# The order of GpSimd's low halves within a slot, in two attention layers on one core

**Profile.** The page is one execution under the profiler, slowest core; times in us unless marked ns, Lnnn a source line. Parts: engine busy times, 40 slices in busy tenths (PEclk is TensorE's granted clock), DMA queues, the critical chain, the costliest instruction groups (busy, mean ns, idle before and its releaser), DMA issues.

```text
span 2767.7 us, 60044 instructions
## 1 busy us (share of the span) xinstructions
PE 2582.0 (93%) x24704; PEld 1591.8 (58%) x24704; DVE 1849.7 (67%) x3456; ACT 1835.9 (66%) x2585; POOL 1238.5 (45%) x891
## 2 busy tenths in 40 slices
PE   8788899999999899999999999998999999999798
PEld 5455454665556565566546655565545665466446
DVE  4587577775767667675777757676676756776424
ACT  3766777666876678666876668766786667866341
POOL 3503664156622665235642566226652366414330
PEclk9988899999999999999999999999999999999899
DMA  6978897879778987788877897788967898778603
GB/s 197 177 147 179 159 188 142 157 150 195 144 149 158 176 182 139 138 171 170 174 143 153 155 195 145 151 155 172 180 137 139 165 175 176 140 126 158 153 16 77
DMA packets 1324529, 429.28 MB, mean 155 GB/s; under 512 B 1249120, under 2 KB 1297632, under 8 KB 1320800
## 3 DMA queue, kind: packets, MB, share of 16 engines
q1 hardware_dynamic: 1321616, 420.20, 77.5%
q10 hardware_dynamic: 2640, 5.24, 0.5%
HBM read 99.51 MB, written 23.07 MB: 44 GB/s over the span
## 4 chain that ended last, share of the span: by engine, by line
PE 67%; DVE 14%; DMA 7%; ACT 6%; issue 4%; POOL 3%; SPq 0%; ACTq 0%; DVEq 0%
PE work L664 37%; PE work L747 10%; PE scores L699 8%; PE scores L664 8%; DMA probs_t<-probs_hl 6%; DVE small L1033 5%; DVE probs_hl L1055 3%; ACT probs L894 2%; ACT probs_hl L908 2%; DVE work L1095 1%; PE work L853 1%; PE work L721 1%; DVE small L1038 1%; POOL g L1368 1%; ACT staging L927 1%
## 5 line engine op out<-in xcount | busy, mean ns | idle before, releaser
L894 ACT ACTIVATE probs<-scores,small 128x1024 f32<-128x1024 f32 x576 | 689.5, 1197 | 556.4 <-DVE small L1038 555.1
L1033 DVE TENSOR_REDUCE small<-scores 128x1 f32<-128x1024 f32 x576 | 700.2, 1216 | 459.3 <-PE scores L699 260.7
L1368 POOL TENSOR_TENSOR nat<-staging,nat 128x512 f16<-128x512 f32 x192 | 269.7, 1405 | 684.6 <-ACT nat L930 684.0
L1363 POOL TENSOR_TENSOR probs_hl<-probs,probs_hl 128x1024 f16<-128x1024 f32 x256 | 546.4, 2142 | 60.1 <-ACT probs_hl L908 59.2
L1055 DVE SCALAR_TENSOR_TENSOR probs_hl<-probs,small,probs_hl 128x1024 f16<-128x1024 f32 x320 | 455.2, 1423 | 17.5 <-ACT probs_hl L908 17.5
L699 PE MATMUL scores<-nat 64*128 64x512 f16 x3072 | 385.0, 385 | 34.3 <-ACT probs L894 33.3
L747 PE MATMUL work<-probs_t,nat 128*64 128x256 f16 x6144 | 370.0, 278 | 43.3 <-DMA probs_t<-probs_hl 43.2
L664 PE MATMUL work<-z,wqkv_pair 128*128 128x512 f16 x1536 | 360.2, 388 | 30.3 <-POOL z L1399 21.5
L908 ACT ACTIVATE probs_hl<-probs,small 128x1024 f16<-128x1024 f32 x320 | 363.9, 1137 | 30.5 <-DVE small L1051 30.5
L747 PEld LDWEIGHTS work<-probs_t,nat 128*64 128x64 f16 x6144 | 340.2, 112 | 71.6 <-issue 41.3
L664 PE MATMUL work<-probs_t,att_u 128*128 128x128 f16 x6144 | 353.9, 219 | 12.8 <-ACT staging L927 7.4
(11 more groups left out here) (112 smaller groups left out, 2602.9 us busy)
## 6 DMA issues: line engine op xcount, KB each, us to landing
wide<-w_wide SPq DMA_DIRECT2D x23, 1024.0 KB, 6.1
wide<-x SPq DMA_DIRECT2D x21, 1024.0 KB, 5.8
y<-x_z SPq DMA_DIRECT2D x32, 512.0 KB, 4.4
wqkv_pair<-w_pairs SPq DMA_DIRECT2D x31, 512.0 KB, 5.0
probs_t<-probs_hl SPq DMA_TRANSPOSE x576, 4.5
z_staging<-x SPq DMA_DIRECT2D x32, 256.0 KB, 3.7
att_u<-x SPq DMA_DIRECT2D x16, 512.0 KB, 4.9
wqkv_pair<-w_pairs SPq DMA_DIRECT2D x31, 256.0 KB, 3.9
```

Source lines behind the costliest of these rows:

```text
L894: nc.scalar.activation(probs32[k % P32_SLOTS], scores[:, k % BANKS0, :, :].rearrange("p a t -> p (a t)"), ACT.Exp, bias=exp_bias[:, k % BA ...
L1033: v.tensor_reduce(neg_max[:, k % BANKS0:k % BANKS0 + 1], scores[:, k % BANKS0, :, :], AX.XY, ALU.max, negate=True).then_inc(neg_max_done, 1)
L1363: g.tensor_tensor(probs_lo[k % BOTH_SLOTS], probs32[k % P32_SLOTS], probs_hi[k % BOTH_SLOTS], ALU.subtract).then_inc(lo_by_gpsimd, 1)
L1368: g.tensor_tensor(split_home(piece, 1), stg[:, STAGE_NO[piece] % 2, :], split_home(piece, 0), ALU.subtract).then_inc(split_done, 1)
```

**Timings so far.**

- median of 3 executions: 2768.7 us (2762.03 to 2768.77)
- profiled execution, its span: 2769.54 us, 2767.7 us
- busy: TensorE, VectorE, ScalarE, GpSimd: 93%, 67%, 66%, 45%
- DMA engines, transposes of probabilities (576): 77.5% busy in queue 1; 4.5 us from issue to landing
- TensorE's waits for transposes, its longest: 43.2 us in 26 waits, 5.1 us
- ScalarE's staging waited for low halves of g: 19.5 us in 12 waits, 1.9 us
- GpSimd waited for high halves of staged pieces (nat, att_u, g): 684.0, 203.4, 58.9 us
- low half of probabilities, of a staged piece (GpSimd): 2.13 us, 1.16 us (median)

**Reference program.**

```python
# layer 0                                   # layer 1
xn  = group_norm(x)                          hn = group_norm(x)
qkv = qkv_w @ xn + qkv_b                     q, k, v = q_w @ hn + q_b, k_w @ hn + k_b, v_w @ hn + v_b
w   = softmax((q*s).T @ (k*s))  # per head   attn = softmax(q.T @ k * C**-0.5)
x   = x + proj_w @ (v @ w.T) + proj_b        y = x + proj_w @ (v @ attn.T) + proj_b
```

**Patch.** In GpSimd's program, the loop over the staged pieces of the slot before moves from the end of the slot to its head. The number and form of the instructions and all waits stay.

```diff
                 for b, s in ALL_SLOTS:
+                    for piece in PIECES_AT.get(earlier(b, s, 1), ()):
+                        if piece in STAGE_NO:
+                            lo_of_stage(piece)
                     if UNIT_NO.get(earlier(b, s, 2)) in LO_POOL_NO:
                         split_lo(UNIT_NO[earlier(b, s, 2)])
                     for piece in PIECES_AT[(b, s)]:
...
                         if s == GN0_SCALES + 1:
                             norm_coefs(NORM_NO[(0, b + 1)])
                         z_los(0, b + 1, z0_at(b).get(s - 1, ()))
-                    for piece in PIECES_AT.get(earlier(b, s, 1), ()):
-                        if piece in STAGE_NO:
-                            lo_of_stage(piece)
```

**Outcome.** Change in run time: +1.6%.

| | before | after |
|---|---|---|
| median | 2768.73 us | 2810.13 us |
| ratio of the changed kernel to the kernel before | | 1.0159, 95% interval 1.0145 to 1.0173 |
| profiled execution, its span | 2769.54 us, 2767.7 us | 2808.76 us, 2806.9 us |
| mean granted clock of TensorE | 0.979 | 0.979 |

What follows compares the result with a forecast made beforehand. The prediction took TensorE, 93% busy, to set the time. It summed 11 us (coefficients) plus 5 (turn of the batch) minus 2 (gain) to about 14 us slower: 2783 us, range 2763 to 2808.

Steps and rivals of the forecast that it cites:

- That GpSimd, though under half busy, makes the kernel slower by waiting: GpSimd, 45% busy, waits at the slot's head for ScalarE's high half, everything behind starts later; slower by over 0.3%: 0.63.
- The turn of the batch: A low half of probabilities ends near 1320.5, its transpose lands near 1325.0, delaying a product: 0.3 to 1 us, 2 to 8 in all.
- Other slots delay probabilities by 2 to 8 us too, but within the slack of their transposes: In slots elsewhere, low halves of probabilities come 2 to 8 us later, but their transposes' slack absorbs this.
- The coefficients in slot 14: Normalisation's coefficients run behind the staged piece, so ScalarE's normalising starts 1.4 us later, eight times: about 11 us lost.
- The gain: Most of ScalarE's 19.5 us wait for low halves of g goes; TensorE waited little behind it: 2 to 3 us gained.

**Why the direction was right and the size and place were wrong.**

**Main cause.** The change costs 41 us (ratio 1.0159), and all of it comes from two of the 72 slots of a period, both around the turn of the batch. With the new order kept everywhere except in slots 1 and 68 the kernel takes the old time (ratio 1.0005, 0.9993 to 1.0016). With it in slot 1 alone it loses 32 us, in slot 68 alone 12 us. In both slots TensorE makes the staged piece late, GpSimd waits for it for 7.52 and 7.31 us at the head of the slot (middle batch), and a low half of probabilities whose input is ready waits behind it. Three more come due meanwhile, and GpSimd makes four in a row, 8.40 us; their transposes go out late and close together, and they are what TensorE's second product and ScalarE's next high half wait for (70.9 us instead of 43.2, and 55.6 instead of 13.5).

**That GpSimd, though under half busy, makes the kernel slower by waiting: right.** Its share fell from 45 to 44% while the kernel lost 41 us. GpSimd takes its instructions strictly in program order, so a wait at the head of a slot holds everything behind it. The Trainium skill says the same: the queues of ScalarE, VectorE and GpSimd are "strict FIFO" (page "PSUM — Partial Sum Buffer", section "Engine vs sequencer instructions"). The trace agrees: a low half whose input was ready at 1319.77 started only at 1332.21, behind the instruction that waited until 1331.09.

**The turn of the batch, put at 0.3 to 1 us per batch and 2 to 8 us in all: the term that failed most.** In slot 1 alone it cost 32 us, 4 us per batch. The prediction followed one low half to one transpose of 4.5 us and one product, and there it was right: the product waits 0.17 us for it in the middle batch. It did not follow the row behind. Three more low halves were due in the same time, each of them of 2.1 us; the next two transposes took the queue 8.64 us instead of 5.95; and the one that came too late was needed by ScalarE, to free one of four buffers for the high half of slot 4. ScalarE waited 5.38 us there, its staging came late, and TensorE stood. The prediction looked for the reader of the data and overlooked the next writer of the buffer. With only the wait put into slot 1, and the old order kept, 16 of the 32 us were lost (19 by the ratio, 1.0067); the other part comes with the 1.16 us of the piece ahead of a row that has no gap left.

**"Other slots delay probabilities by 2 to 8 us too, but within the slack of their transposes": right for most, wrong for slot 68.** There a low half was held back until 1307.43 in the middle batch, with its input ready since 1295.73, and it was the first of a row of four. Alone it costs 12 us. The slack had been taken for each transpose by itself, while in this stretch three of them kept the queue for 9.75 us. The other slots, with the new order in all of them, cost nothing together (1.0005).

**The coefficients in slot 14, put at 1.4 us per batch and 11 us in all: the wrong main term.** With the new order in slot 14 alone the kernel lost 5 us (ratio 1.0019, 1.0007 to 1.0031). In the whole change nothing is left of it: the exponentials of slot 15 come 2.9 us later over seven periods, and slots 16 and 17 give 3.0 us back. The start of the coefficients did move behind the piece, in seven periods and not eight, since the last one has no such piece. But the prediction carried on the length of their chain in the middle batch, 3.47 us, and behind the piece it is 2.45 us. In the middle batch of the kernel before, the last step ran beside a VectorE instruction and took as long as that one, 1.27 us; in five of the seven periods it took 0.20 us, and the chain 2.41. So ScalarE's normalising starts 0.4 us later in every period, after a wait of 0.31 us, and not 1.4 us later. The Trainium skill has a rule for such pairs: a VectorE instruction with two SBUF inputs and a GpSimd instruction that reads SBUF exclude each other for the whole instruction (page "SBUF — State Buffer", section "SBUF: two separate sides"). In the kernel before, the pair of the middle batch (1043.06 to 1044.33 on VectorE, 1043.12 to 1044.39 on GpSimd) agrees with it. A pair in the kernel with the new order in slot 14 alone doesn't: GpSimd's first step of the coefficients ran from 1043.42 to 1044.43, as long as without such a neighbour (1.01 and 1.00 us), inside such a VectorE instruction of 1043.40 to 1044.69 (1.29 us). No run was made to test the rule itself, so why the last step took 1.27 us is not shown.

**The gain, put at 2 to 3 us: about right, and too small to matter.** ScalarE's wait for low halves of g fell from 19.5 to 6.2 us. The exponentials of slot 21 came 6.6 us earlier over seven periods, and slots 22 to 24 gave 3.0 us of it back.

**What stays open.** How much of the 32 us of slot 1 belongs to the plain transfers that go out just ahead of the late transposes. With these transfers issued first, the time was 2802.22 us, and its interval (1.0118 to 1.0164) overlaps that of the changed kernel, so a gain is not shown. Yet in its profiled execution, the fastest of four (2794.45 us), ScalarE's wait for transposes was 28.1 instead of 55.6 us, and the delay gained in slots 4 to 9 was 10.6 us instead of 27.8. There the transfers make most of what slot 1 costs.

**What to carry to other kernels.**

On an engine that works in order, sort the work of a slot by when its input is ready, and not by what kind it is: a wait put at the head of a slot also holds back what is ready behind it. To price a delay, follow not only the first result to its reader, but the whole row that is then worked off with no gap, and for each result both its reader and the next writer of its buffer. Read a term that is to count once per period from several periods: the middle one, with a step of 1.27 us, was not the usual case. Look for the slots where the awaited input comes latest: here two slots of 72 held all of the loss, and one short condition on them takes it away.

**What was not expected of the hardware.**

A step of 4 columns on GpSimd took 1.27 us in the two periods of the kernel before where it started 0.06 us after a VectorE instruction with two inputs in SBUF. In the five where it started about 0.14 us ahead of it, it took 0.20 us; the VectorE instruction, beside which GpSimd then made the low half of a staged piece, took 2.25 us instead of 1.27. A transpose, 4.5 us from issue to landing in the median, took 8.02 us on the chain of the kernel with the new order in slot 1 alone, where it went out right behind three plain transfers, two of them of 512 KB.
